# Residual added by accumulating transfers, and the hidden activations of six chunks kept on chip

## The edit

x2 is stored straight into the result tensor and loaded from there for the quantisation, into two buffers. y is added to it by accumulating transfers that GpSimd issues, from four buffers. The space of x2 goes to h: six slots of one chunk, so that the last six chunks stay on chip and only ten go to DRAM, each stored once it is whole. The down stage takes the chunks in an order that mixes those kept with those loaded, and h is loaded into a ring of four. Loops over chunks and steps are unrolled.

```diff
+KEPT = 6
+FIRST_KEPT = CH - KEPT
+RING = 4
+ORDER = [10, 0, 11, 1, 2, 12, 3, 4, 13, 5, 6, 14, 7, 8, 15, 9]
...
-        hs, hs_end = place(w_end + 4 * IB * STEP, ("hs", [P, 2, IB, STEP], f32))
-        x2, _ = place(x2_at, ("x2", [P, CH * 4, D], f32))
+            ("x2", [P, 2, 4, D], f32), ("xqT", [P, 2, DB, TOK], bf16))
+        hl, hi8, hs_at = place(w_end, ("hl", [P, RING - 1, IB, STEP], f32), ("hi8", [P, 2, IB, STEP], i8))
+        hs, hs_end = place(hs_at, ("hs", [P, KEPT, 2, IB, STEP], f32))
+        used = hs_at + 4 * 2 * IB * STEP * (ORDER[0] % KEPT)
+        hl_more, y_more, _ = place(used, ("hl_more", [P, IB, STEP], f32), ("y_more", [P, 2, 2, D], f32))
...
+        LOADED = [2 * c + half for c in ORDER if c < FIRST_KEPT for half in range(2)]
+        STEPS_AT = [(c, half) for c in ORDER for half in range(2)]
...
             def store_x2(c):
                 sp.wait_ge(x2_made, 4 * (c + 1))
-                sp.dma_start(x2_dram[c], xs[:, c % 4]).then_inc(x2_stored, 16)
+                sp.dma_start(x_out[c], xs[:, c % 4]).then_inc(x2_stored, 16)
...
             def load_x2(c):
-                sp.dma_start(x2[:, tiles_of(4 * c, 4), :], at_index(x2_dram, 0, c)).then_inc(x2_in, 16)
+                wait(sp, xq_step, 4 * (c - 1))
+                sp.dma_start(x2[:, c % 2], x_out[c]).then_inc(x2_in[c % 2], 16)
...
-            def store_h(c, then=lambda: None):
-                for n, (a, b) in enumerate(GROUPS):
-                    sp.wait_ge(h_made, IB * c + b)
-                    for s in range(2):
-                        sp.dma_start(at_index(h_dram, 0, 2 * c + s)[:, a:b, :],
-                                     hs[:, s, a:b, :]).then_inc(h_stored[n], 16)
-                    if n == 0:
-                        then()
+            def store_h(c):
+                sp.wait_ge(h_made, IB * (c + 1))
+                for s in range(2):
+                    sp.dma_start(h_dram[2 * c + s], hs[:, c % KEPT, s]).then_inc(h_stored[c % KEPT], 16)
...
+            for c in range(CH):
+                if c < CH - 2:
                     load_x2(c + 2)
-                    store_h(c, lambda: transpose_xq(c + 1, 1 - half))
+                if c < CH - 1:
+                    transpose_xq(c + 1)
...
+                if c < FIRST_KEPT:
+                    store_h(c)
...
+            for n in range(RING - 1):
+                load_h(n)
+            n = 0
+            for q, (c, half) in enumerate(STEPS_AT):
+                sp.wait_ge(hi8_made, q + 1)
+                if q == 1:
+                    load_h(RING - 1)
+                if c < FIRST_KEPT:
+                    if n + RING < len(LOADED):
+                        load_h(n + RING)
+                    n += 1
...
-            def add_x2(n, chunk):
-                for half in range(2):
-                    pool.wait_ge(y_scaled, 4 * n + 2 * half + 2)
-                    nc.gpsimd.tensor_tensor(y[:, half], y[:, half], x2[:, tiles_of(4 * chunk + 2 * half, 2), :],
-                                            ALU.add).then_inc(y_made, 1)
...
+            for q, (c, half) in enumerate(STEPS_AT):
+                pool.wait_ge(y_scaled, 2 * q + 2)
+                nc.gpsimd.dma_start(x_out[c][:, 2 * half:2 * half + 2, :], y_of(q),
+                                    accum_op=ALU.add).then_inc(y_out[q % 4], 16)
...
-            def scale(q, half, parity_count):
-                wait(dve, y_out[half], parity_count)
+            def scale(q):
+                wait(dve, y_out[q % 4], 16 * (q // 4))
+                if q == 2:
+                    dve.wait_ge(hi8_made, 2)
                 for s in range(2):
                     dve.wait_ge(d_mm, 2 * q + s + 1)
-                    v.tensor_tensor(y[:, half, s, :], work[:, 2 * half + s, :], sdrow[:],
+                    v.tensor_tensor(y_of(q)[:, s, :], work[:, 2 * (q % 2) + s, :], sdrow[:],
                                     ALU.mult).then_inc(y_scaled, 1)
```

More of the change, by code:

```diff
@@ L117, in build @@
         W_T, Wd_T, w_end = place(w_at, ("W_T", [P, 2, DB, I], bf16), ("Wd_T", [P, IB, D], bf16))
-        x2_at = (USABLE - CH * 4 * D * 4) // 64 * 64
         att_at = w_at + 2 * 2 * DB * I
@@ L168, in build @@
         mask_i, _ = place(xn_at, ("mask_i", [P, S // P, KEYS], i32))
-        xq_i8, xq, sil, _ = place(w_end, ("xq_i8", [P, 4, D], i8), ("xq", [P, 4, D], bf16),
-                                  ("sil", [P, 2, TOK], f32))
-        hs, hs_end = place(w_end + 4 * IB * STEP, ("hs", [P, 2, IB, STEP], f32))
-        xqT, _ = place(hs_end, ("xqT", [P, 2, DB, TOK], bf16))
-        x2, _ = place(x2_at, ("x2", [P, CH * 4, D], f32))
-        raw_d, wi8_d, wbf_d, _ = place(x2_at + (CH - 2) * 4 * 4 * D, ("raw_d", [P, I], f32), ("wi8_d", [P, I], i8),
-                                       ("wbf_d", [P, I], bf16))
-        hl, hi8, _ = place(w_end, ("hl", [P, 3, IB, STEP], f32), ("hi8", [P, 2, IB, STEP], i8))
+        xq_i8, xq, sil, x2, xqT, b1_end = place(
+            w_end, ("xq_i8", [P, 4, D], i8), ("xq", [P, 4, D], bf16), ("sil", [P, 2, TOK], f32),
+            ("x2", [P, 2, 4, D], f32), ("xqT", [P, 2, DB, TOK], bf16))
+        hl, hi8, hs_at = place(w_end, ("hl", [P, RING - 1, IB, STEP], f32), ("hi8", [P, 2, IB, STEP], i8))
+        assert b1_end <= hs_at
+        hs, hs_end = place(hs_at, ("hs", [P, KEPT, 2, IB, STEP], f32))
+        assert hs_end <= USABLE
+        spare = hs_at + 4 * 2 * IB * STEP * (KEPT - 1)
+        raw_d, wi8_d, wbf_d, _ = place(spare, ("raw_d", [P, I], f32), ("wi8_d", [P, I], i8), ("wbf_d", [P, I], bf16))
         hq, y, sdrow, ones, _ = place(w_at, ("hq", [P, 2, IB, STEP], bf16), ("y", [P, 2, 2, D], f32),
@@ L192, in build @@
         vm_dram = nc.dram_tensor("vm_dram", [KEYS], f32, kind="Internal").ap()
-        x2_dram = nc.dram_tensor("x2_dram", [CH, P, 4, D], f32, kind="Internal").ap()
-        h_dram = nc.dram_tensor("h_dram", [STEPS, P, IB, STEP], f32, kind="Internal").ap()
+        h_dram = nc.dram_tensor("h_dram", [2 * FIRST_KEPT, P, IB, STEP], f32, kind="Internal").ap()
         x_in = x.rearrange("b s d -> (b s) d").rearrange("(c p j) d -> c p j d", p=P, j=4)
@@ L228, in build @@
         b1_step, b1_pow, b1_red, xq_scaled = map(sem, ("b1_step", "b1_pow", "b1_red", "xq_scaled"))
-        x2_in, xq_step, xq_made, xqt_go, xqt_in, xqt_mm, xqt_first = map(
-            sem, ("x2_in", "xq_step", "xq_made", "xqt_go", "xqt_in", "xqt_mm", "xqt_first"))
+        xq_step, xq_made, xqt_go, xqt_in, xqt_mm, xqt_first = map(
+            sem, ("xq_step", "xq_made", "xqt_go", "xqt_in", "xqt_mm", "xqt_first"))
+        x2_in = [sem(f"x2_in{n}") for n in range(2)]
         gu_mm, sil_made, h_made, h_max = map(sem, ("gu_mm", "sil_made", "h_made", "h_max"))
-        h_stored = [sem(f"h_stored{n}") for n in range(3)]
+        h_stored = [sem(f"h_stored{n}") for n in range(KEPT)]
         b2_step, b2_red, sd_mm, sdrow_made = map(sem, ("b2_step", "b2_red", "sd_mm", "sdrow_made"))
[L234 to L237, removed]
+        h_in = [sem(f"h_in{n}") for n in range(RING)]
+        hi8_made, hq_made, d_mm, y_scaled = map(sem, ("hi8_made", "hq_made", "d_mm", "y_scaled"))
+        y_out = [sem(f"y_out{n}") for n in range(4)]
         block = stack.enter_context(nc.Block())
@@ L264, in build, with ring, y_of @@
         WS = 4
-        GROUPS = [(0, 4), (4, 8), (8, IB)]
+        LOADED = [2 * c + half for c in ORDER if c < FIRST_KEPT for half in range(2)]
+        STEPS_AT = [(c, half) for c in ORDER for half in range(2)]
+        def ring(n):
+            return hl[:, n % RING] if n % RING < RING - 1 else hl_more[:]
+        def y_of(q):
+            return y[:, q % 4] if q % 4 < 2 else y_more[:, q % 4 - 2]
         @block.sync
@@ L383, in _, with transpose_xq @@
             store_x2(CH - 1)
-            def transpose_xq(c, half):
+            def transpose_xq(c):
                 for j in range(4):
@@ L391, in transpose_xq @@
                         sp.sem_inc(xqt_go, 1)
-                    sp.dma_start_transpose(xqT[:, half, :, j * P:(j + 1) * P], xq[:, j, :]).then_inc(xqt_in, 16)
-            def store_h(c, then=lambda: None):
-                for n, (a, b) in enumerate(GROUPS):
-                    sp.wait_ge(h_made, IB * c + b)
-                    for s in range(2):
-                        sp.dma_start(at_index(h_dram, 0, 2 * c + s)[:, a:b, :],
-                                     hs[:, s, a:b, :]).then_inc(h_stored[n], 16)
-                    if n == 0:
-                        then()
+                    sp.dma_start_transpose(xqT[:, c % 2, :, j * P:(j + 1) * P], xq[:, j, :]).then_inc(xqt_in, 16)
+            def store_h(c):
+                sp.wait_ge(h_made, IB * (c + 1))
+                for s in range(2):
+                    sp.dma_start(h_dram[2 * c + s], hs[:, c % KEPT, s]).then_inc(h_stored[c % KEPT], 16)
             sp.wait_ge(x2_stored, 16 * CH)
             sp.wait_ge(ln2_max, CH + 3)
-            sp.wait_ge(x2_in, 16)
             load_x2(1)
@@ L410, in transpose_down @@
```

(120 more changed lines are left out.)

## The computation

```python
x = x + jnp.tanh(g_xattn[0]) * _L0_xattn_ref(_layernorm(x), ctx_1024, ctx_1024, mask, ...)
x = x + jnp.tanh(g_ffn[0]) * _L0_ffn_ref(_layernorm(x), ...)

def _act_fake_quant(x, clip_factor):
    scale = jax.nn.sigmoid(clip_factor) * jnp.max(jnp.abs(x)) / QMAX
    return jnp.clip(_ste_round(x / scale), -QMAX - 1.0, QMAX) * scale

def _L0_ffn_ref(x, clip_x, clip_down, w_gate, w_up, w_down):     # I = 1408
    xq = _act_fake_quant(x, clip_x[0])
    gate = jnp.einsum('bsh,ih->bsi', xq, _weight_fake_quant(w_gate))
    up = jnp.einsum('bsh,ih->bsi', xq, _weight_fake_quant(w_up))
    h = _act_fake_quant(jax.nn.silu(gate) * up, clip_down[0])
    return jnp.einsum('bsi,hi->bsh', h, _weight_fake_quant(w_down))
```

## Where the time went without the edit

| what | before |
|---|---|
| median of 3 runs | 1265.32 us (1265.17 to 1267.99) |
| the profiled execution: its own time, its span | 1266.18 us, 1264.4 us |
| TensorE busy, mean granted clock | 1141.7 us (90%), 0.971 |
| VectorE / ScalarE / GpSimd busy | 900.4 / 709.2 / 648.8 us |
| read from and written to HBM | 96.39 MB, 83.49 MB |

### One profiled run, no edit

How to read it: one execution, slowest core, us unless ns; L and a number is a source line. 1 busy time by engine, 2 the same in 40 slices (tenths; PEclk the granted TensorE clock), 3 DMA queues, 4 the chain that set the end, 5 groups by cost and what they waited for, 6 DMA issues and landing times. The chain is left out here.

```text
span 1264.4 us, 18600 instructions
## 1 busy us (share of the span) xinstructions
PE 1141.7 (90%) x6318; PEld 710.9 (56%) x6365; DVE 900.4 (71%) x1310; ACT 709.2 (56%) x1139; POOL 648.8 (51%) x434
## 2 busy tenths in 40 slices
PE   5676999999999999999999869999999999798897
PEld 4255677777677776777777644334444444343333
DVE  3543777777777777777767857898889898644554
ACT  3454677767777677766767333544333333554452
POOL 4255777977788777877787630000000000266666
PEclk9887899999999999999999989999999999899999
DMA  7318356555655656465554365897766663699995
GB/s 253 161 19 222 77 146 163 126 156 144 155 127 151 160 152 155 90 167 137 129 117 64 88 181 183 241 265 243 251 224 224 236 224 133 248 366 350 357 357 222
DMA packets 267588, 235.96 MB, mean 187 GB/s; under 512 B 233855, under 2 KB 234367, under 8 KB 256896
## 3 DMA queue, kind: packets, MB, share of 16 engines
q1 hardware_dynamic: 267088, 231.32, 61.4%
q10 hardware_dynamic: 432, 3.78, 0.9%
HBM read 96.39 MB, written 83.49 MB: 142 GB/s over the span
## 5 line engine op out<-in xcount | busy, mean ns | idle before, releaser
L804 PE MATMUL work<-xqT,W_T 128*128 128x512 bf16 x992 | 231.9, 381 | 9.5 <-DVE hs L1443 5.5
L804 PEld LDWEIGHTS work<-xqT,W_T 128*128 128x128 bf16 x1024 | 97.0, 98 | 138.2 <-DVE hs L1443 25.1
L841 PE MATMUL work<-Wd_T,hq 128*128 128x512 bf16 x689 | 156.9, 383 | 16.5 <-DVE hq L1502 15.6
L574 POOL PARTITION_ALL_REDUCE gmr<-gm x1 | 0.4, 353 | 327.2 <-DVE gm L1480 327.2
L538 POOL TENSOR_TENSOR Pl<-Pr,Ph 128x1232 f16<-128x1232 f32 x64 | 156.8, 2451 | 20.1 <-ACT Ph L944 20.1
L1098 ACT ACTIVATE sil<-work,wsc 128x512 f32<-128x512 f32 x128 | 87.8, 687 | 124.3 <-PE work L804 111.4
L531 POOL TENSOR_TENSOR Pr<-Pr,r 128x1232 f32<-128x1232 f32 x64 | 144.2, 2253 | 5.0
L580 POOL TENSOR_TENSOR y<-y,x 128x1024 f32<-128x1024 f32 x32 | 111.4, 3482 | 67.8 <-DVE y L1508 67.8
L524 POOL TENSOR_TENSOR fd<-Pr 128x624 f32<-128x624 f32 x60 | 92.3, 1538 | 71.1 <-ACT Pr L936 71.1
L841 PEld LDWEIGHTS work<-Wd_T,hq 128*128 128x128 bf16 x704 | 67.8, 99 | 106.8 <-issue 30.6
L1133 ACT ACTIVATE hi<-hl,scl 128x2816 int8 (+1 forms) x30 | 79.3, 2642 | 79.4 <-DMA hl<-h_dram 74.9
(11 more groups left out here) (176 smaller groups left out, 2465.8 us busy)
## 6 DMA issues: line engine op xcount, KB each, us to landing
hl<-h_dram SPq DMA_DIRECT2D x30, 1408.0 KB, 9.0
h_dram<-hs SPq DMA_DIRECT2D x60, 512.0 KB, 3.4
xs<-in_x SPq DMA_DIRECT2D x16, 1024.0 KB, 5.1
x_dram<-xs SPq DMA_DIRECT2D x16, 1024.0 KB, 5.1
x<-x_dram SPq DMA_DIRECT2D x16, 1024.0 KB, 5.4
out_x<-y SPq DMA_DIRECT2D x32, 512.0 KB, 5.5
h_dram<-hs SPq DMA_DIRECT2D x30, 384.0 KB, 2.8
kimg_dram<-Kimg SPq DMA_DIRECT2D x1, 4928.0 KB, 13.1
```

What stands on the lines that cost most here:

```text
L804: last = nc.tensor.matmul(psum, W_T[:, k, kb, it * P:(it + 1) * P], xqT[:, half, kb, :], start=(kb == 0), stop=(kb == DB - 1))
L841: last = nc.tensor.matmul(work[:, 2 * half + s, :], hq[:, half, it, s * P:(s + 1) * P], Wd_T[:, it, :], start=(it == 0), stop=(it == IB - 1))
```

## On the chip

Run time went down by 1.1%.

The kernel after took 1252.99 us (median of 4 runs, 1249.49 to 1255.04); before, with its runs of that comparison, 1266.65 us. The ratio is 0.9885, interval 0.9854 to 0.9917: 1.1% faster. The profiled execution has a span of 1251.3 us against 1264.4.

A forecast was written before the change was run, and what follows sets the result against it. The prediction took TensorE to bound gate and up, and a ring of scaling, addition and store in two buffers to hold up the down stage. Sum: 1265 - 14 - 2 + 2 = 1251 us, range 1241 to 1281.

The forecast's parts named there:

- this ring: Down stage: scaling y 0.69 us, GpSimd's addition 3.54, store 6.18, in two buffers; about 11 us per two steps, TensorE under 10.
- GpSimd's addition taken out of the ring: Down stage: the change removes the 3.54 us addition from the ring and makes four buffers of two.
- the smaller traffic (46 MB for 60): Down stage: 20 steps of h loaded instead of 30, 28.8 MB instead of 43.3; the 16.8 MB of y stay.
- an accumulating transfer costs little more than a plain one: Down stage condition: if true, 46 MB instead of 60, TensorE sets the step again, about 14 us gained.
- the prediction's argument for the other side: Down stage: accumulation reads its destination, 62 MB against 60, still transfer-bound; with late transposes about 1274 us; slower 0.34.
- the 352 GB/s of before as a limit: Down stage, argument for slower: y counted double at the same 352 GB/s keeps the stage bound by transfers.
- 14 us of TensorE's 16.5 us of idle time: Down stage: most of TensorE's 16.5 us idle time goes, a gain of about 14 us.
- the burst of stores of h: First ten chunks: 2.9 MB a chunk stored ahead of x2's load can delay transposes, 1 to 2 us for all.
- GpSimd's last addition: End of the kernel: the transfer stays and this addition goes, saving some 2 us.
- -14, -2 and +2: Terms in us: down stage idle time gone, last addition gone at the end, late transposes in the first ten chunks.

## Afterwards

### Why the prediction came out right, and which steps of it did not hold

The forecast of 1251 us, range 1241 to 1281, met 1252.99. The eight kernels side by side, all with the same matmuls in the down stage. Before, measured again beside the six test kernels, took 1268.1 to 1268.9 us, so differences of 2 us between rows say little. Of each idle time of TensorE 3 to 4 us lie ahead of the stage's first matmul.

| kernel | buffers of y | h loaded, MB | y goes out by | TensorE idle, us | median, us |
|---|---|---|---|---|---|
| before | 2 | 43.3 | addition, plain store | 16.5 | 1266.65 |
| before, four buffers | 4 | 43.3 | addition, plain store | 3.8 | 1252.62 |
| before, 7 of 11 blocks of h loaded | 2 | 27.5 | addition, plain store | 3.7 | 1252.89 |
| after | 4 | 28.8 | accumulation | 3.9 | 1252.99 |
| after, two buffers | 2 | 28.8 | accumulation | 18.2 | 1271.8 |
| after, one chunk kept | 4 | 43.3 | accumulation | 21.6 | 1274.84 |
| after, addition left out | 4 | 28.8 | plain store | 4.6 | 1250.3 |
| after, one chunk kept, addition left out | 4 | 43.3 | plain store | 3.9 | 1249.06 |

**The main cause is the number of buffers of y.** With two, the next scaling waits until scaling, addition and store of two steps earlier are through, about 11 us per two steps where TensorE takes 9.5. Four buffers in the kernel before, with only two loops unrolled besides, brought it to 1252.62 us, as fast as the whole change; and the changed kernel with two buffers, its loops unrolled too, took 1271.8 us, as slow as before (1268.1 beside it). The prediction named this ring from the chain of waits, and that step held.

**GpSimd's addition taken out of the ring, and the smaller traffic (46 MB for 60), were counted as causes as well: that step failed.** Moving the addition into the transfer brings nothing by itself, as the changed kernel with two buffers shows: there accumulating transfers of 5.8 to 13.4 us, 9.7 on average, replaced an addition of 3.5 and a store of 6. Nor were bytes the limit before: with four buffers the same 60 MB moved at 415 GB/s in the same stretch of the stage in which before moved 352. Cutting the loads to 27.5 MB with two buffers also took 1252.89 us, but by the ring: a store beside the shorter loads landed in 3.9 us instead of 5.5, and the ring fell under 9 us per two steps.

**The forecast rested on the condition that an accumulating transfer costs little more than a plain one: it costs twice.** Per MB it took 5.40 us of sixteen engines, and 2.53 with the addition left out. That the engines were busier beside it does not explain this: plain stores beside 43.3 MB of loads, with the engines as busy, took 2.46. So the prediction's argument for the other side, that y counts double and the stage stays bound by transfers, had the right price. What it had wrong was the pace: it took the 352 GB/s of before as a limit, while the engines gave about 418, counting accumulated bytes twice, where transfers did set the pace (one chunk kept, accumulation left in). By estimate from that, 28.8 MB of loads and 2 · 16.8 of y are 62.4 MB, or 149 us, just inside the loop's 153.8. With 43.3 MB of loads they are 76.9 MB, 184 us; that loop took about 175 us, and its kernel 1274.84. With plain stores and the same 43.3 MB the kernel took 1249.06. Keeping six chunks is therefore what makes accumulation affordable, and not a gain by itself. The Trainium skill, "Collectives: The Full Stack", section "The bandwidth ceiling: the fold count and why AG ≠ RS ≠ AR", says of the reduction there that it is slower for its two source reads and not for its add, by a measured ratio of 1.93; the 5.40 to 2.53 here, 2.1, agrees, though these runs show the ratio and not its reason.

**Sizes.** The down loop was to gain 14 us of TensorE's 16.5 us of idle time, and gained 16.7, from 170.55 to 153.81 us. The 13.6 us of idle time that lay inside the loop all went; the busy time of the matmuls, which the forecast left as it was, fell by another 3.1, from 156.9 to 153.8. The gate and up stage was to lose 1 to 2 us, as the burst of stores of h would hold up the transposes: TensorE waited 1.2 us for them, 0.4 before, and yet the stage was 1.1 us shorter. It was as short, 315.7 us, with 15 chunks stored, so the six kept chunks are not the reason; what is stays open. The tail behind the last matmul was to lose 2 us with GpSimd's last addition. That sign was wrong: it grew from 6.35 to 8.75 us, and with the addition left out of the transfer it was 5.5, so the accumulation costs 3.3 us there. That the sum came out so close is luck: -14, -2 and +2 were forecast, and -16.7, +2.4, -1.1 and +2.3 came, the last a start of the gate and up stage that differs as much between traces of kernels that are alike up to there.

### What to carry to other kernels

A busy share of 0.96 on the transfer engines did not mean here that bytes were the limit. Find the ring in the chain of waits, add up its pieces, and try one more pair of buffers before moving work or saving traffic: here 8 KB of buffer per partition did what a rebuilt stage did. An accumulating transfer was dear in engine time and in landing, so count its bytes twice, give it more buffers, and look at the last one, which nothing hides.

### What the runs showed of the hardware

The same transfers show a busy share of the transfer engines of 0.96 at 352 GB/s with two buffers of y and 1.01 at 415 with four: the share hardly moved while the traffic rose by 63 GB/s, so it does not tell how much more would pass. The Trainium skill, "Perfetto Trace Analysis", section "Identifying the Most-Contended Engine", calls occupancy misleading for transfers and goes by bytes per second; this trace agrees, with those two pairs of numbers. The most that a window of 40 us showed was 426 GB/s. 512 KB of y added by a transfer landed in 5.6 to 6.6 us on nearly idle engines, in 12.3 (median) beside 20 loads of h and in 22.1 beside 30. At the very end, with nothing else under way, traffic peaked at 234 GB/s with the addition, in slices of 0.35 us, and at 447 GB/s without it, in slices of 0.28: half the pace even on idle engines.
